# Loops on the engines written out as straight code in a one-core transformer kernel

## The chip, the cores and the metric

The kernel runs on one core of a Trainium2 chip. The metric is the device time of one execution in microseconds (us). A core has five engines with their own instruction streams: TensorE (PE, whose weight loads are shown apart as PEld), VectorE (DVE), ScalarE (ACT), GpSimd (POOL) and SyncE (SP, which issues DMAs). They meet only through semaphores.

## The reference

Sixteen sequences of 256 tokens of width 128 (4,096 tokens) go through four layers. Each layer adds to `x` a normalised attention and then a normalised feed-forward part:

```python
x = x + layernorm(attn(layernorm(x)))
x = x + layernorm(ffn(layernorm(x)))
```

The attentions are: a masked single-head one (L0a), one over 64 landmarks with six rounds of an iterative matrix inverse (L1a), and two with rotary positions and 16 heads of width 8 (L2a, L3a). The feed-forward parts are a gated one (L0f), one with 64 routed experts (L1f), one with 16 experts chosen by groups (L2f) and a ternary one with three hidden layers (L3f).

## The kernel before

The eight stages run one after the other, `x` staying in on-chip memory. Between two stages all engines meet. In a stage the tokens are cut into blocks: 8 blocks of 512 tokens, in L1a 16 blocks of 256. Every engine runs the same list of blocks with its own part of the work, and a block is software-pipelined: while block n is computed, block n+1 or n+2 is prepared and block n-1 is finished. Buffers come in pairs, so a block's parity `s` chooses the buffer, and a loop body holds two blocks, one of each parity.

The blocks are produced in three places. `blocks` (L62) writes the first and last block as straight code and runs those between in `eng.Fori` (a hardware loop), two per pass; it serves L0a, the four feed-forward stages, the SP queues that load the rotary stages' stacks, and the final store: 3 passes, so 2 jumps back, for 8 blocks. `bodies` in `rope_attention` (L1098) writes blocks -2, -1, 0, then loops over blocks 1 to 6 in 3 passes, then writes blocks 7 and 8 (block 8 only finishes block 7). `bodies` in `landmark_attention` (L1546) writes blocks -1 and 0, loops over 1 to 14 in 7 passes (6 jumps back), then writes 15 and 16.

Inside a loop the block number is a register. Semaphore counts that depend on it are worked out by the engine's sequencer with small register instructions, and `wait_apart` (L31) puts such a wait on an instruction of its own, followed by a semaphore increment; with a constant count there is neither.

Several tests read `isinstance(n, int)`. In `rope_attention`, `absent` (L1019) leaves out steps of blocks that don't exist only where n is a constant. Block 6 is a loop block, so it also prepares a block 8 that nobody uses: the steps `stats`, `norm` (L1442, L1443), `xT` (L1198), `q` and `k` (L1204), and `part` and `store` (L1294). A step that is absent is not free: `skip_filling` and `skip_emptying` (L967, L975) keep the ring's counts by a wait for the former user and an increment.

What sets the order: each engine runs its instructions in program order; the rotary stages' order is the list `STEPS` (L1002), the landmark stage's is the list of inverse rounds with the extra work of `AUX` (L1523) put between. In a rotary block the scores of half the heads read stacks that SP fills by 7 DMAs (L1339, L1342), which wait until the exps of the block before have read the stacks (L1333).

The lines named below: L1629 inverse matmuls of L1a; L1141 and L1153 score and exp matmuls of the rotary stages; L1202, L1208 and L1210 transposes and q and k matmuls; L144, L148, L175 and L179 statistics of the two norms; L333 the down projection of a feed-forward stage; L457 its hidden product.

Of the kernel before, what the change touches and what calls it, by code (L numbers as in the profile page):

```python
# [13 lines left out]
BATCHES, SEQ = 16, 256  # L14
# [10 lines left out]
def wait(eng, sem, count):  # L25

    if not (isinstance(count, int) and count <= 0):
        eng.wait_ge(sem, count)

def wait_apart(eng, sem, count, passed):  # L31

    eng.wait_ge(sem, count)
    if not isinstance(count, int):
        eng.sem_inc(passed, 1)
# [25 lines left out]
def blocks(eng, count, body):  # L62

    body(0, 0, True, False)
    with eng.Fori(0, (count - 2) // 2) as i:
        body(2 * i + 1, 1, False, False)
        body(2 * i + 2, 0, False, False)
    body(count - 1, (count - 1) % 2, False, True)

class Core:
# [18 lines left out]
class Stage:  # L91
# [13 lines left out]
    def sem(self, name):  # L105
        self.sems.append(self.nc.alloc_semaphore(f"{self.name}_{name}"))
        return self.sems[-1]
# [10 lines left out]
class Norms:  # L118
# [80 lines left out]
    def store(self, sp):  # L199

        def block(n):
            wait_apart(sp, self.yn_free, n + 3, self.core.sp_passed)
            at = bass.ds(self.tiles * n, self.tiles)
            sp.dma_start(self.core.out[:, at, :], self.core.x[:, at, :]).then_inc(self.core.stored, 16)

        count = TILES // self.tiles
        blocks(sp, count, lambda n, s, first, last: block(n))
        sp.wait_ge(self.core.stored, 16 * count)
# [22 lines left out]
def ffn_stage(nc, core, name, items, down, at, weights, prepare=None, router=None, final_bias=None,  # L231
# [6 lines left out]
    with ExitStack() as ctx:  # L238
# [50 lines left out]
        with nc.Block() as block:  # L289
            @block.tensor  # L290
            def _(pe):
# [77 lines left out]
                if route:  # L369
                    route.pe_logits(pe, 0, xnT[:, 0, :], xnT_done)  # L370
                    if first_expert == 0:
                        route.pe_transpose(pe, 0)
                blocks(pe, count, body)
                post_transpose(count - 1, (count - 1) % 2)

# [7 lines left out]
            def _(eng):  # L383
# [44 lines left out]
                if route:  # L428
                    route.act_exp(eng, 0)
                    if first_expert == 0:  # L430
                        route.act_copy(eng, 0, 0, item_full, 0, down_done, 0)
                blocks(eng, count, body)

            @block.vector
# [546 lines left out]
def rope_attention(nc, core, name):  # L981
# [13 lines left out]
    w, tiles, count, HALF = core.w, FFN_TILES, FFN_BLOCKS, HEADS // 2  # L995
# [47 lines left out]
    with ExitStack() as ctx:  # L1043
# [26 lines left out]
        stored = [sem(f"parts_of_{b}_stored") for b in range(2)]  # L1070
# [25 lines left out]
            return n - 1 if p == 0 and STEPS[i][1] == 1 and kind != "exp" else n  # L1096

        def bodies(eng, body):  # L1098
            for n in (-2, -1, 0):
                body(n, n % 2)  # L1100
            with eng.Fori(0, (count - 2) // 2) as i:
                body(2 * i + 1, 1)
                body(2 * i + 2, 0)
            body(count - 1, (count - 1) % 2)
            body(count, count % 2)

        def present(n, i):
            if isinstance(n, int) and n == count:
# [4 lines left out]
        with nc.Block() as block:  # L1113
            @block.tensor
            def _(pe):
# [116 lines left out]
                for signal, c in core.loaded(name):  # L1232
                    pe.wait_ge(signal, c)
                bodies(pe, body)

            @block.scalar
            def _(eng):
# [83 lines left out]
                for signal, c in core.loaded(name):  # L1321
                    eng.wait_ge(signal, c)
                bodies(eng, body)

            @block.sync
            def _(sp):
                core.weights.prefetch(sp, name)
                def load(n, s, b, h):

                    wait_apart(sp, stored[b], 16 * n + 16, core.sp_passed)
                    if not (isinstance(n, int) and n == 0):
                        wait(sp, *R.filling(n + 1, ("exp", b, 4 * h + 3)))  # L1333
                    run, part = HALF * SEQ, D * SEQ
                    for x in range(2):
                        for i in range(3):
                            base = scratch.offset + ((s * 2 + b) * 6 + 3 * x + (0 if x == 0 else i)) * part + h * HD * run
                            which = [part, 3] if x == 0 else [0, 3]
                            sp.dma_start(stack[b][x][3 * HD * i:3 * HD * i + 3 * HD, h * HALF:h * HALF + HALF, :],  # L1339
                                         bass.AP(scratch.tensor, base, [which, [1, HD * run]]))\  # L1340
                                .then_inc(loaded[b][h], 16)
                    sp.dma_start(stack[b][0][ROWS:ROWS + 3, h * HALF:h * HALF + HALF, :], fixed[:, 0, :, :])\  # L1342
                        .then_inc(loaded[b][h], 16)

                def body(n, s):
                    for b in range(2):
                        for h in range(2):
                            load(n, s, b, h)

                sp.wait_ge(stack_cleared, 1)  # L1350
                sp.wait_ge(pool_cleared, 2)
                for b in range(2):
                    for h in range(2):
                        sp.dma_start(stack[b][1][ROWS:ROWS + 3, h * HALF:h * HALF + HALF, :], fixed[:, 1, :, :])\
                            .then_inc(ones_loaded, 16)
                blocks(sp, count, lambda n, s, first, last: body(n, s))
                for b in range(2):
                    sp.wait_ge(stored[b], 16 * (count + 1))
                if stage.last:
                    norms.store(sp)  # L1360

            @block.vector
            def _(dve):
# [97 lines left out]
                for signal, c in core.loaded(name):  # L1461
                    dve.wait_ge(signal, c)
                bodies(dve, body)

            @block.gpsimd
# [36 lines left out]
def landmark_attention(nc, core):  # L1502
# [41 lines left out]
            step[0] not in front + back and 0 <= n < BATCHES  # L1544

    def bodies(eng, body):  # L1546
        body(-1, 1)
        body(0, 0)
        with eng.Fori(0, (BATCHES - 2) // 2) as i:
            body(2 * i + 1, 1)  # L1550
            body(2 * i + 2, 0)
        body(BATCHES - 1, 1)
        body(BATCHES, 0)

    with ExitStack() as ctx:
        stage = Stage(nc, ctx, core, name)
# [55 lines left out]
        with nc.Block() as block:  # L1612
            @block.tensor
            def _(pe):
# [115 lines left out]
                for signal, c in core.loaded(name):  # L1730
                    pe.wait_ge(signal, c)
                pe.wait_ge(cleared, 1)
                bodies(pe, body)

            @block.sync
# [6 lines left out]
            def _(eng):  # L1742
# [74 lines left out]
                for signal, c in core.loaded(name):  # L1817
                    eng.wait_ge(signal, c)
                eng.wait_ge(cleared, 1)
                bodies(eng, body)  # L1820

            @block.vector
            def _(dve):
# [96 lines left out]
                for signal, c in core.loaded(name):  # L1920
                    dve.wait_ge(signal, c)
                bodies(dve, body)

            @block.gpsimd
# [315 lines left out]
```

## Time and profile before

| | |
|---|---|
| median of 3 runs | 3148.09 us (3144.36 to 3148.14) |
| span of the profiled execution, first to last instruction | 3145.5 us |
| PE busy | 2639.5 us (84%) |
| DVE busy | 1774.8 us (56%) |
| ACT busy | 1227.0 us (39%) |
| POOL busy | 762.3 us (24%) |

The profiled execution's own time is told by its span alone; what lies around it is not shown, and the median of the runs is 2.6 us above that span. Busy time of PE is modelled at its ends and does not mean that PE is at its peak. "PEclk" is the share of the full TensorE clock that was granted. "<-issue" behind an idle time means that the engine waited for nothing that the profile shows.

### The profile page before, as it was taken

How to read it: one execution, taken by the hardware profiler on the slowest of the kernel's cores; microseconds unless marked ns; L12 is line 12 of the kernel's file. 1: busy time of each engine (PE TensorE's matmuls, PEld its weight loads, DVE VectorE, ACT ScalarE, POOL GpSimd, SP SyncE). 2: the span in 40 equal slices, each digit the busy share in tenths (PEclk: the TensorE clock that was granted, in tenths of full speed). 3: DMA queues.
4: the chain of work that ended last, by engine and by line, in shares of the span. 5: the costliest groups of instructions: out<-in, count | busy, mean ns of one | idle time of the engine just before them, and what ended most of it. 6: DMA issues, size and time to landing. Idle time of an engine off the chain costs nothing. (4 is left out here: it accounts for less than half of the span.)

```text
span 3145.5 us, 48565 instructions
## 1 busy us (share of the span) xinstructions
PE 2639.5 (84%) x15352; PEld 1661.7 (53%) x15352; DVE 1774.8 (56%) x4636; ACT 1227.0 (39%) x2219; POOL 762.3 (24%) x751
## 2 busy tenths in 40 slices
PE   6679999999999979999567777699975777779998
PEld 4437878878888864444234444344432444434443
DVE  7656666666665744544466665576655666622211
ACT  3324443443534424444144455233313454533332
POOL 2233444444444420000312121000012121110000
PEclk9899999999999989999778888899987888889999
DMA  1010000000000000000121211000011211200000
GB/s 48 7 38 1 2 2 2 1 1 2 1 2 1 1 14 1 0 0 0 51 83 60 70 68 49 14 1 1 1 37 69 75 64 62 74 1 7 7 7 7
DMA packets 57720, 73.11 MB, mean 23 GB/s; under 512 B 6616, under 2 KB 44696, under 8 KB 57040
## 3 DMA queue, kind: packets, MB, share of 16 engines
q1 hardware_dynamic: 26768, 54.67, 4.8%
q10 hardware_dynamic: 29952, 14.95, 1.7%
q8 instruction: 111, 1.82, 0.2%
q0 software_dynamic: 832, 1.21, 0.2%
q14 instruction: 57, 0.47, 0.0%
HBM read 53.51 MB, written 16.25 MB: 22 GB/s over the span
## 5 line engine op out<-in xcount | busy, mean ns | idle before, releaser
L1938 POOL TENSOR_TENSOR L1a_less_7A<-attention_weights,L1a_7A_and_z 128x512 f32<-128x512 f32 x192 | 242.0, 1273 | 299.8 <-ACT L1a_7A_and_z L1743 203.8
L314 PE MATMUL L3f_G<-L3f_hidden,ffn_weights 128*128 128x512 f32 x512 | 227.2, 597 | 12.6 <-DVE L3f_hidden L449 12.6
L1388 DVE TENSOR_REDUCE L3a_neg_max<-L3a_R 128x4 f32<-128x1024 f32 x128 | 154.9, 1220 | 111.9 <-PE L3a_R L1141 98.3
L1388 DVE TENSOR_REDUCE L2a_neg_max<-L2a_R 128x4 f32<-128x1024 f32 x128 | 155.0, 1220 | 110.8 <-PE L2a_R L1141 99.4
L1629 PE MATMUL L1a_G<-L1a_7A_and_z 128*128 128x128 f32 x1536 | 207.7, 280 | 10.0 <-ACT L1a_7A_and_z L1743 9.8
L1629 PEld LDWEIGHTS L1a_G<-L1a_7A_and_z 128*128 128x128 f32 x1536 | 192.1, 193 | 36.4 <-ACT L1a_7A_and_z L1743 18.4
L1845 DVE SCALAR_TENSOR_TENSOR L1a_C<-L1a_G,L1a_less_7A 128x512 f32<-128x512 f32 x192 | 131.5, 691 | 138.4 <-POOL L1a_less_7A L1938 84.5
L1629 PE MATMUL L1a_G<-L1a_C,L1a_7A_and_z 128*128 128x128 f32 x1536 | 201.5, 278 | 2.2 <-DVE L1a_C L1845 2.0
L1629 PE MATMUL L1a_G<-L1a_7A_and_z,L1a_D_quarter 128*128 128x144 f32 x1280 | 186.9, 290 | 16.9 <-DVE L1a_D_quarter L1849 16.8
L1629 PEld LDWEIGHTS L1a_G<-L1a_C,L1a_7A_and_z 128*128 128x128 f32 x1536 | 189.8, 192 | 16.2 <-DVE L1a_C L1845 6.7
L1629 PEld LDWEIGHTS L1a_G<-L1a_7A_and_z,L1a_D_quarter 128*128 128x128 f32 x1280 | 170.9, 191 | 43.1 <-DVE L1a_D_quarter L1849 29.0
L1260 ACT ACTIVATE L2a_expT<-L2a_R,zero 128x1024 f32<-128x1024 f32 x128 | 139.2, 1113 | 105.6 <-PE L2a_R L1153 96.7
L1260 ACT ACTIVATE L3a_expT<-L3a_R,zero 128x1024 f32<-128x1024 f32 x128 | 138.7, 1113 | 106.5 <-PE L3a_R L1153 97.6
L333 PE MATMUL L1f_Y<-L1f_hidden,ffn_weights 128*128 128x512 f32 x320 | 168.3, 607 | 13.7 <-DVE L1f_hidden L457 11.8
L314 PEld LDWEIGHTS L3f_G<-L3f_hidden,ffn_weights 128*128 128x128 f32 x512 | 96.6, 191 | 135.3 <-issue 111.7
L317 PE MATMUL L1f_G<-L1f_xnT,ffn_weights 128*128 128x512 f32 x320 | 164.8, 601 | 0.0
L457 DVE TENSOR_TENSOR L1f_hidden<-L1f_C,L1f_activated 128x512 f32<-128x512 f32 x128 | 88.5, 691 | 134.5 <-ACT L1f_activated L399 71.4
L1141 PE MATMUL L3a_R<-L3a_k_stack,L3a_q_stack 96*128 96x256 bf16 x512 | 92.5, 312 | 81.8 <-DMA L3a_q_stack<-L3a_fixed_rows 75.2
L1141 PE MATMUL L2a_R<-L2a_k_stack,L2a_q_stack 96*128 96x256 bf16 x512 | 93.5, 314 | 78.7 <-DMA L2a_q_stack<-L2a_fixed_rows 73.3
L449 DVE SCALAR_TENSOR_TENSOR L3f_hidden<-L3f_U,ffn_weights,L3f_activated 128x512 f32<-128x512 f32 x32 | 23.3, 745 | 235.7 <-ACT L3f_activated L399 235.5
L399 ACT ACTIVATE L2f_activated<-L2f_G,zero 128x512 f32<-128x512 f32 (+1 forms) x104 | 71.5, 687 | 213.8 <-PE L2f_C L324 198.2
L1849 DVE SCALAR_TENSOR_TENSOR L1a_D_quarter<-L1a_G,attention_weights 128x512 f32<-128x512 f32 x192 | 130.1, 689 | 34.6 <-PE L1a_G L1629 27.7
(445 smaller groups left out, 5451.2 us busy)
## 6 DMA issues: line engine op xcount, KB each, us to landing
L2a_q_stack<-L2a_scratch SPq DMA_DIRECT2D x96, 96.0 KB
L2a_k_stack<-L2a_scratch SPq DMA_DIRECT2D x96, 96.0 KB
L3a_q_stack<-L3a_scratch SPq DMA_DIRECT2D x96, 96.0 KB
L3a_k_stack<-L3a_scratch SPq DMA_DIRECT2D x96, 96.0 KB
L2a_scratch<-L2a_parts ACTq DMA_DIRECT2D x18, 384.0 KB, 4.0
L3a_scratch<-L3a_parts ACTq DMA_DIRECT2D x18, 384.0 KB, 4.1
ffn_weights<-in_L1f_w SPq DMA_DIRECT2D x2, 1024.0 KB, 6.8
ffn_weights<-in_L3f_h SPq DMA_DIRECT2D x2, 1024.0 KB, 7.4
```

The lines of the kernel that those rows point to most:

```text
L314: ins = pe.matmul(G[b][0:it.rows, :], w, hid[:, items[src].buffer, :], start=j == 0, stop=j == len(it.deep) - 1)
L317: ins = pe.matmul(G[b][0:it.rows, :], it.gate, xnT[:, s, :], start=True, stop=True)
L333: ins = pe.matmul(Y[:, :], w, hid[0:items[k].rows, items[k].buffer, :], start=j == 0, stop=j == len(down) - 1 and not more)
L399: eng.activation(out, G[b][0:it.rows, :], it.func, bias=core.zero[0:it.rows, :] if it.bias is None else it.bias, scale=1.0 if it.scale is ...
L457: ins = dve.tensor_tensor(out, C[b][0:it.rows, :], a, ALU.mult)
L1141: ins = pe.matmul(out[:, q, :], stack[b][0][:, h, at:at + 128], stack[b][1][:, h, :], start=True, stop=True)
L1260: eng.activation(P[:, j % 4, :, :, :], chunk[R.slot(step)][:, :].rearrange("p (h k t) -> p h k t", h=2, k=2), ACT.Exp, bias=core.zero[:, : ...
L1388: dve.tensor_reduce(nmax[:, b, c // 4, c % 2, at:at + 4], src, AX.X, ALU.max, negate=True).then_inc(R.emptied(step), 1)
L1629: ins = pe.matmul(out, lhsT, rhs, start=True, stop=True)
L1845: dve.scalar_tensor_tensor(C[:, at, :], src, 1.0 / 49.0, E[:, at, :], ALU.mult, ALU.add)\
L1849: dve.scalar_tensor_tensor(Dm[:, at, :], src, -0.25 / 7.0, matrix(W("thirteen_quarters")[:, :], 4), ALU.mult, ALU.add).then_inc(read[g], 1)
L1938: pool.tensor_tensor(E[:, 4 * g:4 * g + 4, :], matrix(W("fifteen")[:, :], 4), AZ[:, 4 * g:4 * g + 4, 0:128], ALU.subtract)\
```

## The change

`blocks` and both `bodies` become Python loops, so that every block is written out with a constant number. With constants, `wait_apart` adds no increments, `isinstance(n, int)` holds everywhere, and block 6 of the two rotary stages prepares nothing. The count that SP waits for at the end of a rotary stage falls by one block.

```diff
 def blocks(eng, count, body):
-    body(0, 0, True, False)
-    with eng.Fori(0, (count - 2) // 2) as i:
-        body(2 * i + 1, 1, False, False)
-        body(2 * i + 2, 0, False, False)
-    body(count - 1, (count - 1) % 2, False, True)
+    for n in range(count):
+        body(n, n % 2, n == 0, n == count - 1)
...
         def bodies(eng, body):
-            for n in (-2, -1, 0):
+            for n in range(-2, count + 1):
                 body(n, n % 2)
-            with eng.Fori(0, (count - 2) // 2) as i:
-                body(2 * i + 1, 1)
-                body(2 * i + 2, 0)
-            body(count - 1, (count - 1) % 2)
-            body(count, count % 2)
...
-                    sp.wait_ge(stored[b], 16 * (count + 1))
+                    sp.wait_ge(stored[b], 16 * count)
...
     def bodies(eng, body):
-        body(-1, 1)
-        body(0, 0)
-        with eng.Fori(0, (BATCHES - 2) // 2) as i:
-            body(2 * i + 1, 1)
-            body(2 * i + 2, 0)
-        body(BATCHES - 1, 1)
-        body(BATCHES, 0)
+        for n in range(-1, BATCHES + 1):
+            body(n, n % 2)
```

## Rows read from the trace of the kernel before

**Rows 1.** The page's part 1: span; busy time, share, instructions of each engine.

```profile
span 3145.5 us, 48565 instructions
PE 2639.5 (84%) x15352; PEld 1661.7 (53%) x15352; DVE 1774.8 (56%) x4636; ACT 1227.0 (39%) x2219; POOL 762.3 (24%) x751
```

**Rows 2.** Busy time by stretch, stages L1a and L2a: stretch, length, engines, PEclk, DMA.

```profile
223.90:1157.30 933.40, 857.79 (x7088) 754.12 (x7088) 576.30 (x1312) 386.98 (x1089) 408.72 (x374) 0.97 0.02 5
...
1531.10:1982.70 451.60, 320.12 (x2508) 190.86 (x2508) 283.57 (x613) 202.03 (x245) 101.08 (x82) 0.82 0.19 66
```

**Rows 3.** Busy time by stretch, L1a's blocks 1 to 3, 14, all 14.

```profile
312.55:366.36 53.81, 51.96 (x446) 46.06 (x445) 35.97 (x82) 24.10 (x68) 25.35 (x23) 1.00 0.01 2
366.36:422.78 56.42, 52.10 (x446) 46.03 (x444) 36.64 (x83) 24.11 (x68) 25.38 (x23) 1.00 0.01 2
422.78:480.75 57.97, 54.26 (x443) 47.95 (x444) 35.26 (x81) 24.10 (x68) 25.39 (x23) 0.94 0.01 1
...
1051.67:1105.41 53.74, 51.95 (x446) 46.06 (x445) 35.95 (x82) 24.10 (x68) 25.37 (x23) 1.00 0.01 1
sum 792.86, PE 741.37 PEld 655.84 DVE 503.29 ACT 337.45 POOL 355.29; mean PE 52.96 PEld 46.85 DVE 35.95 ACT 24.10 POOL 25.38
```

**Rows 4.** Line L1549, L1a's loop branches: ns min/median/max, first and last start.

```profile
L1549 PEldq COMPARE_BRANCH  x7: 83/3507/3718, 419.0 to 1104.3; - x7
...
L1549 DVEq COMPARE_BRANCH  x7: 50/56/62, 420.4 to 1105.7; - x7
```

**Rows 5.** PE in order of time behind a jump back in L1a: start, length.

```profile
422.78 1.04 PE L1629 MATMUL L1a_G<-L1a_K_diagonal 128*128 128x128 f32 x7 [2.53 <-issue]
...
425.66 2.17 PE L1629 MATMUL L1a_G<-L1a_K_diagonal 128*128 128x128 f32 x9 [1.84 <-issue]
```

**Rows 6.** Busy time by stretch, L2f's blocks 2 and 3.

```profile
2083.17:2124.69 41.52, 39.99 (x112) 17.35 (x110) 28.07 (x94) 13.58 (x19) 3.70 (x5) 1.00 0.00 1
2124.69:2168.18 43.49, 40.04 (x111) 17.36 (x110) 29.82 (x103) 13.47 (x19) 3.70 (x5) 1.00 0.00 1
```

**Rows 7.** In order of time behind a jump back in L2f.

```profile
2126.27 0.87 DVE L144 BATCH_NORM_STATS2 L2f_pre_stats<-x_all 128x6 f32 x4 [2.60 <-issue]
...
2131.66 1.12 PE L333 MATMUL L2f_Y<-L2f_hidden,ffn_weights 128*128 128x512 f32 x2 [2.51 <-DVE L2f_hidden L457]
```

**Rows 8.** PE's branches at lines L66 (all `blocks`) and L1101 (rotary loops).

```profile
L66 PEldq COMPARE_BRANCH  x15: 76/215/243, 52.9 to 3091.6; - x15
...
L1101 PEldq COMPARE_BRANCH  x6: 83/215/230, 1736.3 to 2739.9; - x6
```

**Rows 9.** Busy time by stretch, one loop block of L1f and of L0a.

```profile
1261.68:1305.96 44.28, 42.50 (x128) 18.53 (x126) 22.43 (x68) 18.91 (x26) 3.67 (x6) 1.00 0.00 1
...
66.79:79.85 13.06, 10.63 (x49) 7.61 (x48) 12.04 (x39) 5.62 (x14) 3.76 (x6) 0.87 0.00 0
```

**Rows 10.** DVE in order of time in L0a: a loop block, the last block.

```profile
77.98 0.38 DVE L179 BATCH_NORM_AGGREGATE L0a_post_mean_var<-L0a_post_stats 128x2 f32<-128x6 f32 x4 [0.16 <-DVE L0a_post_stats L175]
...
116.40 0.38 DVE L179 BATCH_NORM_AGGREGATE L0a_post_mean_var<-L0a_post_stats 128x2 f32<-128x6 f32 x4
```

**Rows 11.** PE in order of time in L2a: blocks 6 and 7.

```profile
1895.25 1.03 PE L1141 MATMUL L2a_R<-L2a_k_stack,L2a_q_stack 96*128 96x256 bf16 x4 [5.15 <-DMA L2a_q_stack<-L2a_fixed_rows]
...
1909.45 0.61 PE L1153 MATMUL L2a_R<-L2a_q_stack,L2a_k_stack 96*128 96x256 bf16 x4 [0.25 <-DVE L2a_v L1428]
...
1943.10 1.04 PE L1141 MATMUL L2a_R<-L2a_k_stack,L2a_q_stack 96*128 96x256 bf16 x4 [5.25 <-DMA L2a_q_stack<-L2a_fixed_rows]
...
1955.62 1.05 PE L1153 MATMUL L2a_R<-L2a_q_stack,L2a_k_stack 96*128 96x256 bf16 x8 [0.27 <-ACT L2a_expT L1260]
```

**Rows 12.** Groups by line in 1895 to 1911 us: PE's q and k matmuls.

```profile
L1208 PE MATMUL L2a_R<-L2a_xnT,attention_weights 128*128 128x512 f32 x4 | 2.1, 618 | 0.0
L1210 PE MATMUL L2a_R<-L2a_xnT,attention_weights 128*128 128x512 f32 x4 | 2.0, 592 | 0.0
```

**Rows 13.** The page's part 3, one queue of instructions: packets, MB, share of 16 engines.

```profile
q8 instruction: 111, 1.82, 0.2%
```

## The prediction

> **What bounds the kernel now.** I read the page's first part, then the table by stage, then each stage's blocks. PE is busy 84% of a span of 3145.5 us, no other engine more than 56% [rows 1]; so time that PE stands still is the first candidate. The table by stage shows two kinds of stage [rows 2]. In L1a PE is busy 857.79 of 933.40 us at a granted clock of 0.97; in L2a it is busy only 320.12 of 451.60 us at 0.82, so something else sets that stage's pace.
>
> For L1a the next view is busy time block by block [rows 3]. Every block has the same work, but not the same length: block 1, in the loop's first pass, takes 53.81 us, block 14, the last, 53.74 us; block 2, whose end is a jump back, takes 56.42, and block 3 behind the jump 57.97. In the last two, two things differ: PE is idle longer, and in block 3 it is also busy longer for the same matmuls (54.26 against 51.96 us) at a granted clock of 0.94 against 1.00. The view of the branch's own line says where this comes from [rows 4]: PE's branch takes 83 ns where it isn't taken and about 3.5 us at the six jumps, while DVE's takes 50 to 62 ns throughout. In order of time, PE stands idle behind the jump for 2.53 us and, a few matmuls later, for 1.84 us, both put down to "issue": it waited for no other engine [rows 5]. I read both as instructions that aren't there yet.
>
> L2f has the same sickness on another engine. Its block 2 takes 41.52 us and block 3, behind a jump, 43.49 us [rows 6]; behind the jump DVE stands 2.60 us for "issue", and PE then waits 2.51 us for DVE's hidden product [rows 7]. In all other loops PE's branches take at most 243 ns [rows 8], and the blocks of L1f, 44.28 us each, are nearly filled by PE's 42.50 [rows 9]. L0a is bound by DVE: 12.04 of 13.06 us [rows 9]. In the rotary stages PE waits over 5 us in each half-block for the 7 DMAs that fill a stack, and those wait for the exps before them [rows 11].
>
> **The change part by part.** *L1a's jumps.* The 14 loop blocks take 792.86 us [rows 3]. As straight code each should take what a block takes that has no jump at either end, the mean of 53.81 and 53.74 us: 14 x 53.775 = 752.85. The gain is 40.0 us, or 6.67 us for each of six jumps. It has two terms: blocks 2 and 3 together lose 56.42 + 57.97 - 2 x 53.78 = 6.8 us, of which 2.53 + 1.84 = 4.37 us are PE's idle time [rows 5] and (54.26 + 52.10) - 2 x 51.96 = 2.4 us are matmuls that take longer [rows 3], since the clock falls to its lower level (1.2 GHz) for a few us after PE stood still. If the idle time goes, nothing is left that would make the clock fall: in blocks 1 and 14 it was 1.00. What comes next in these blocks is PE itself, busy 51.96 of 53.81 us.
>
> The first pass and the blocks ahead of and behind the loop are already fetched in sequence, and no stall is seen there. Straight code only makes more of that. Queue 8 brought 111 packets of 16.4 KB [rows 13], which I take as PE's instructions; with every loop written out the text grows, but a packet of 16 KB each dozen us is little.
>
> *L2f's jumps.* Two jumps, each 43.49 - 41.52 = 1.97 us [rows 6]: 3.9 us. DVE's stall is longer (2.60), but DVE is busy only 29.82 of 43.49 us and catches up part of it; the block's difference is the price.
>
> *Jumps elsewhere* (L0a, L0f, L1f, L3f, the rotary stages, the queue of SP): PE's branch of at most 243 ns [rows 8] runs on the sequencer ahead of the matmuls. I take nothing; above that bound lie 15 + 6 branches x 0.24 = 5 us if none of it were hidden.
>
> The Trainium skill, page "Runtime: NRT & Kernel Launch", section "Instruction fetch mechanics", says that a taken branch whose target lies outside a window of two pages, of 256 instructions each, makes the sequencer fetch before it goes on. L2a alone has 2508 matmuls, so a body of two of its eight blocks is longer than that, and by that rule PE's jumps in L1f and both rotary stages would stall as L1a's do, six more stalls of 3.5 us, for a sum some 20 us larger. By rows 8 none of these jumps takes more than 243 ns, so the trace disagrees for these bodies, and the sum goes by the trace.
>
> *Waits set apart.* With constant counts the increments behind such waits go. In L0a DVE is the bound, and the aggregate of a norm starts 0.16 us after the statistics in a loop block, and at once in the block that is already written out [rows 10]. Two norms a block, six loop blocks, 0.12 to 0.16 us each: 1.4 to 1.9 us; I take 1.5. Elsewhere PE or the stack's DMAs hide DVE. The most that they could be worth in the rotary stages, if two such waits lay in each of 12 half-blocks of both stages at 0.16 us, would be 7.7 us; a half-block's cycle passes through DVE only at the row maxima, so I take nothing and keep some 3 us for the range.
>
> *The missing preparation in block 6.* In it go the transposes, q and k matmuls, the norm of 4 tiles and the store. It counts only where it lies in the cycle from scores to exps. In L2a, block 6's second half runs from 1895.25 to the last exps at 1909.45 + 0.61 = 1910.06: 14.81 us. Block 7 does the same without the preparation: 1943.10 to 1955.62 + 1.05 = 1956.67, 13.57 us [rows 11]. The difference, 1.2 us for each of two stages, is what I take: 2.4 us. From below the bound is zero (the rest hides behind the 5.15 us that PE waits for the stack anyway); from above it is PE's whole work on q and k in that stretch, 2.1 + 2.0 = 4.1 us [rows 12], 8.2 for both. The absent steps' waits and increments that keep the ring's counts go to PE's, DVE's and ACT's sequencers, all of them idle for some of this time. SP has fewer DMAs to wait for at the end, which nobody else waits for until the stage's end. Its own 7 DMAs stay as they are; with constants its first may start some 0.05 us earlier, which I count at nothing.
>
> The **sum**: 40.0 + 3.9 + 1.5 + 2.4 = 47.8 us. The profiled execution's span of 3145.5 becomes 3097.7; the median of the runs, 3148.1, stands 2.6 above that span, and so does the forecast: 3100.3, said as 3100.
>
> **The rivals.** *Only the standstill comes back.* If the lower clock in L1a's blocks hung on the number of blocks run without a pause, and not on the pause, the gain there would be 6 x 4.37 = 26.2 instead of 40.0 us: 3114. Against it: blocks 1 and 14 are at 1.00 [rows 3].
>
> *The rotary stages gain more.* All of q's and k's matmuls come back (8.2 instead of 2.4 us), and the increments are worth 3 us: 8.8 us more, 3091. For it: the cycle of scores, exps and stack is closed, and any delay on it counts fully. Against it: PE waits for the stack over 5 us in each half [rows 11].
>
> *The stalls come from the supply of instructions, not from the jump.* Then L1a's and L2f's blocks stay as they are, and only 1.5 + 2.4 = 3.9 us come back: 3144, which can't be told from no change (about 0.2%, or 6.3 us, is what a measurement of this kernel can tell). For it: the second idle time, 1.84 us, stands some matmuls behind the jump [rows 5]. Against it: the first pass is fetched just so and has none of them.
>
> *Slower.* Stages whose loops now repeat without a stall (L0a, L0f, L1f, L2a, L3a, L3f) must have new instructions brought in for every block. If fetching in sequence fell behind wherever a wait, a burst of DMAs or many short instructions meet a new page, each miss would cost what a jump in L1a costs PE's sequencer, 3.5 us [rows 4]. To turn the 47.8 us round it takes 14 misses; with 21, one for each jump that is cheap now [rows 8], it is 73.5 us lost against 47.8 gained: 3174. The rotary stages, where DMAs move 66 GB/s, are its likeliest place. Against it: their blocks written out already, and every first pass, show no such stall.
>
> **How the numbers follow.** The forecast with its small terms has a chance of 0.74; more from the rotary stages 0.13; only the standstill 0.08; the supply 0.03; slower 0.02. The time is the forecast's, 3100. The range goes down to 3088, the rotary rival with 3 us more for the branches that are hidden now, and up to 3110, two thirds of the way to the rival with the lower clock; it leaves out most of the last three cases, some 0.15 together. Faster by over 0.2% takes the first three cases, 0.95; no change the supply's 0.03; slower 0.02.
>
> **What would show it.** L1a's blocks at 53.7 to 53.9 us each, a granted clock of 1.00 in the stage, and no "issue" ahead of its inverse matmuls; L2f's blocks at 41.5 us. In L2a and L3a the second half of block 6 near 13.6 us. DVE's aggregate in L0a right behind the statistics. Queue 8 with some three times its packets or more, none of them ahead of an idle engine. The forecast is wrong if "issue" turns up in stages that had none, if L1a's clock stays at 0.97, or if L2f's PE still waits for DVE in blocks 3 and 5.

## The result, and the profile after

The changed kernel takes 3067.13 us (median), the kernel before 3146.23 us beside it: a ratio of 0.9751, 95% interval 0.9737 to 0.9764. That is 79 us less, where 48 were forecast; the measured time lies below the range. The sign and the largest term held, and a whole kind of cost was all but missing from the sum.

The page's first part and queue 8, which the prediction took as PE's instructions, in its third, after, to be read beside [rows 1, 13]:

```profile
span 3068.2 us, 42907 instructions
PE 2613.8 (85%) x15328; PEld 1651.5 (54%) x15328; DVE 1761.2 (57%) x4604; ACT 1221.2 (40%) x2211; POOL 746.9 (24%) x739
...
q8 instruction: 125, 2.05, 0.3%
```

The program issues 5,658 instructions fewer, and PE is busy 26 us less; half of that is L1a's, with the same 7,088 matmuls, where the clock no longer falls. Queue 8 brought 125 packets where it had brought 111, and within L1a even 57 where it had been 75: straight code costs little in fetches, since L1a's loop had been fetched again and again. That the queue is PE's fits: PE has 14,608 instructions in L1a after (matmuls, weight loads and its sequencer's own), which is 256 for each of the 57 packets.

Where the 77 us of the span come from is read from busy time by stage, each stage from its first instruction to the next stage's: stretch, length, then PE, PEld, DVE, ACT and POOL, PEclk and the DMAs' share and GB/s. Before, in the order L0a, L1a, L1f, L2a, L2f, L3a, L3f (L0f lies between the first two and is left out):

```profile
8.51:129.26 120.75, 82.33 (x384) 59.96 (x384) 97.28 (x320) 46.34 (x113) 30.64 (x42) 0.92 0.06 16
...
223.88:1157.83 933.95, 857.79 (x7088) 754.12 (x7088) 576.32 (x1312) 386.98 (x1089) 408.73 (x374) 0.97 0.02 5
1157.83:1531.11 373.28, 345.64 (x1008) 151.69 (x1008) 182.64 (x552) 150.08 (x207) 29.55 (x40) 0.97 0.01 3
1531.11:1983.78 452.67, 320.12 (x2508) 190.86 (x2508) 283.57 (x614) 202.03 (x245) 101.09 (x82) 0.82 0.19 66
1983.78:2341.32 357.54, 321.74 (x880) 141.09 (x880) 233.05 (x788) 107.13 (x151) 29.60 (x40) 0.97 0.01 3
2341.32:2792.67 451.35, 316.71 (x2508) 189.23 (x2508) 283.74 (x614) 201.59 (x245) 100.44 (x81) 0.82 0.19 66
2792.67:3142.48 349.81, 320.07 (x768) 140.42 (x768) 64.09 (x224) 104.82 (x128) 29.55 (x40) 0.98 0.02 5
```

The same of after:

```profile
8.25:126.87 118.62, 81.80 (x384) 60.41 (x384) 96.96 (x319) 46.31 (x113) 30.65 (x42) 0.92 0.06 18
...
220.30:1112.03 891.73, 844.53 (x7088) 742.98 (x7088) 574.19 (x1313) 387.26 (x1089) 409.02 (x374) 0.98 0.02 5
1112.03:1481.41 369.38, 344.84 (x1008) 155.05 (x1008) 182.55 (x552) 150.04 (x207) 29.54 (x40) 0.97 0.01 3
1481.41:1926.27 444.86, 314.55 (x2496) 188.11 (x2496) 278.41 (x598) 198.56 (x241) 93.20 (x76) 0.81 0.19 66
1926.27:2271.66 345.39, 317.50 (x880) 142.65 (x880) 232.73 (x788) 107.33 (x151) 29.63 (x40) 0.96 0.01 4
2271.66:2714.94 443.28, 311.90 (x2496) 186.11 (x2496) 278.52 (x597) 198.28 (x241) 92.54 (x75) 0.82 0.19 66
2714.94:3065.23 350.29, 323.20 (x768) 141.76 (x768) 63.90 (x224) 105.42 (x128) 29.56 (x40) 0.97 0.02 6
```

| stage | measured gain, us | forecast, us |
|---|---|---|
| L0a | 2.1 | 1.5 |
| L0f | 1.2 | 0 |
| L1a | 42.2 | 40.0 |
| L1f | 3.9 | 0 |
| L2a | 7.8 | 1.2 |
| L2f | 12.2 | 3.9 |
| L3a | 8.1 | 1.2 |
| L3f | -0.5 | 0 |

L1a came as told. The reader should look at what the forecast called zero: L1f, two thirds of L2f's gain, and most of the rotary stages' (L2a, L3a). In the rotary stages a difference of a few us between two traces proves little: among four traces in which they have the code of after (this one and three of the runs below that change other stages) L2a takes 442.71 to 444.86 us and L3a 438.10 to 443.28. By block, in busy time by stretch of after (a block of L1a, one of L1f, one of L2f, two of L3f):

```profile
364.44:417.97 53.53, 51.93 (x445) 46.06 (x444) 35.81 (x82) 24.10 (x68) 25.41 (x23) 1.00 0.01 2
...
1215.22:1258.85 43.63, 42.43 (x127) 19.11 (x126) 22.40 (x68) 18.90 (x26) 3.69 (x6) 1.00 0.00 0
2064.62:2104.70 40.08, 39.22 (x112) 17.56 (x110) 28.91 (x100) 13.58 (x19) 3.71 (x5) 1.00 0.00 1
2762.15:2803.76 41.61, 39.33 (x98) 17.37 (x97) 8.06 (x28) 13.17 (x16) 3.69 (x5) 1.00 0.02 7
2803.76:2847.07 43.31, 41.02 (x98) 17.95 (x97) 8.06 (x28) 13.16 (x16) 3.69 (x5) 0.96 0.02 6
```

L1f's blocks went from 44.28 [rows 9] to 43.63 us, and L2f's from 41.52 [rows 6] to 40.08, although in neither of those blocks of before had an engine stood still behind a jump. So something was saved in every loop block, not at the jumps.

What it was is seen in DVE in order of time. An instruction of L2f's router and the product that follows the router's piece, before and after:

```profile
2104.81 0.09 DVE L678 MATCH_VALUE_LOAD L2f_groups_left<-L2f_seek,L2f_group_best 128x8 f32 x1 [0.15 <-DVE L2f_seek L676]
...
2105.68 0.69 DVE L451 TENSOR_TENSOR L2f_activated_up<-L2f_U,L2f_activated 128x512 f32<-128x512 f32 x1 [0.23 <-DVE L2f_groups_left L678]
```

```profile
2085.96 0.09 DVE L675 MATCH_VALUE_LOAD L2f_groups_left<-L2f_seek,L2f_group_best 128x8 f32 x1
...
2086.63 0.69 DVE L448 TENSOR_TENSOR L2f_activated_up<-L2f_U,L2f_activated 128x512 f32<-128x512 f32 x1
```

Ahead of the first stands a wait set apart: the gap of 0.15 us that the prediction priced, but for L0a's norms alone. `wait_apart` also stands in the routers, behind some links of their chains. Ahead of the second stands no such wait, only an ordinary one whose count was worked out from a register, and the gap was 0.23 us. In it lies the arithmetic (line L441 in that stretch); it starts only when the router's last instruction is done, since in the program it stands behind the wait for it:

```profile
L441 DVEq ALU_OP  x1: 40/40/40, 2105.5 to 2105.5; - x1
```

How many such pieces of arithmetic there were is told by the groups of line L28 (`wait`), before; after, the line has none:

```profile
L28 PEldq ALU_OP  x1126: 32/32/36, 314.7 to 2737.9; - x188
L28 ACTq ALU_OP  x737: 35/35/44, 315.4 to 2740.0; - x185
L28 DVEq ALU_OP  x602: 40/40/45, 148.1 to 2738.4; - x151
```

### The profile page after: what moved, and what is told of

The parts are those of the page before. It is cut to its first block and busy times, and to the rows that moved or that the text cites. A ratio compares the mean times of both kernels' runs of the same rounds, so it can differ in the third digit from the quotient of the medians.

```text
span 3068.2 us, 42907 instructions
## 1 busy us (share of the span) xinstructions
PE 2613.8 (85%) x15328; PEld 1651.5 (54%) x15328; DVE 1761.2 (57%) x4604; ACT 1221.2 (40%) x2211; POOL 746.9 (24%) x739
## 5 line engine op out<-in xcount | busy, mean ns | idle before, releaser
L311 PE MATMUL L3f_G<-L3f_hidden,ffn_weights 128*128 128x512 f32 x512 | 230.6, 605 | 15.9 <-DVE L3f_hidden L446 15.9
L1616 PEld LDWEIGHTS L1a_G<-L1a_7A_and_z,L1a_D_quarter 128*128 128x128 f32 x1280 | 170.3, 190 | 42.1 <-DVE L1a_D_quarter L1836 27.9
```

The lines of the kernel that those rows point to most:

```text
L311: ins = pe.matmul(G[b][0:it.rows, :], w, hid[:, items[src].buffer, :], start=j == 0, stop=j == len(it.deep) - 1)
L1616: ins = pe.matmul(out, lhsT, rhs, start=True, stop=True)
```

## The experiments

Three questions: how much of the 79 us were jumps; what constant counts were worth, and on which engine; and what block 6 was. After the trace of the changed kernel, Theory A put 44 us of the 77 down to the jumps and the rest, some 33, to constant counts and to block 6, whose part it put at some 10.

**All counts from registers, without a jump.** Straight code, but blocks 1 to 6 (1 to 14) get their numbers from registers, one for each pass (`passes` holds them):

```diff
-    with eng.Fori(0, (count - 2) // 2) as i:
+    for i in passes:
         body(2 * i + 1, 1, False, False)
         body(2 * i + 2, 0, False, False)
```

> Every block is straight code, as in the change, but blocks 1 to 6 (1 to 14 in L1a) still get their numbers from registers, so every count is worked out by the sequencers, the waits set apart keep their increments, and block 6 still prepares a block 8. No jump is left. Theory A (the jumps cost what the blocks next to them showed, 40.0 us in L1a and 3.9 in L2f, and the rest of the 77 us gained comes from constant counts and from block 6): 44 us less than before, about 3102; blocks of L1a at 53.8, of L2f at 41.5, of L1f still at 44.3, half-blocks of L2a as before. Rival B (all of the gain comes from the loops' code being fetched again at each jump, in every stage): near the changed kernel plus block 6's preparation, 3070 to 3077; L1f's blocks at 43.6, L2f's at 40.1.

3105.63 us, ratio 0.9873 (0.9856 to 0.9889): 40.6 us less than before, 38.5 more than the changed kernel. By stage (L1a, L1f, L2a, L2f, L3a):

```profile
224.84:1120.51 895.67, 845.62 (x7088) 744.23 (x7088) 576.24 (x1312) 386.77 (x1089) 407.79 (x374) 0.98 0.02 5
1120.51:1494.40 373.89, 345.45 (x1008) 151.84 (x1008) 182.70 (x552) 149.99 (x207) 29.50 (x40) 0.97 0.01 3
1494.40:1946.50 452.10, 319.18 (x2508) 190.50 (x2508) 283.74 (x614) 202.06 (x245) 101.01 (x82) 0.82 0.19 67
1946.50:2300.24 353.74, 320.94 (x864) 141.10 (x880) 233.24 (x788) 107.28 (x151) 29.53 (x40) 0.96 0.01 4
2300.24:2755.59 455.35, 323.10 (x2508) 191.67 (x2508) 283.57 (x614) 202.03 (x245) 100.37 (x81) 0.80 0.19 66
```

Theory A holds. Without its jumps L1a is 38.3 us shorter than before and L2f 3.8, close to the prediction's 40.0 and 3.9; L1f and the rotary stages don't gain at all. Their whole gain, 8.35 us of L2f's and 3.9 of L1a's came with the constants and with block 6. (L3a is even 4 us longer here than before, at a clock of 0.80; the profiled execution took 4.7 us more than the median of its run, so little should be read into that.)

**Increments kept.** In the changed kernel:

```diff
     eng.wait_ge(sem, count)
-    if not isinstance(count, int):
-        eng.sem_inc(passed, 1)
+    eng.sem_inc(passed, 1)
```

> The changed kernel, but each wait set apart is again followed by its semaphore increment, in all blocks, the written-out ones too; counts are constants. Theory A1 (the increments are what constant counts save, 0.11 to 0.12 us each on DVE where it holds PE up): L0a's blocks go from 12.57 back to about 12.8 to 13.0, L1f's from 43.63 to 44.1, L2f's from 40.08 to 40.8; in all 10 to 15 us more, about 3080. Rival A2 (the sequencers' register arithmetic ahead of waits is what was saved): no change, 3067, L1f's blocks at 43.6, L2f's at 40.1.

3080.32 us, ratio 0.9789 (0.9773 to 0.9806): 13 us more than the changed kernel. L2f takes 350.20 us, 4.8 more than after, and its blocks 40.6 to 40.8; L0a's blocks go from 12.57 to 12.78; L1f's stay within 0.07 us of after. Stage L2f:

```profile
1935.00:2285.20 350.20, 319.12 (x864) 141.04 (x880) 232.88 (x789) 107.44 (x151) 29.64 (x40) 0.96 0.01 4
```

So A1 is right in L0a and where DVE's router is dense, and in L1f, whose blocks had lost 0.65 us, it is not: the increments are back there and the blocks stay short, which leaves the arithmetic ahead of ordinary waits (A2) as the price. Both exist. The 13 us are more than the increments of before had cost: here the written-out blocks have them too, 193 on DVE where there had been 148.

**DVE's counts in the feed-forward stages alone.** The added argument makes the numbers of blocks 1 to 6 registers again.

```diff
-                blocks(dve, count, body)
+                blocks(dve, count, body, True)
```

> The changed kernel, but in the four feed-forward stages DVE alone gets the numbers of blocks 1 to 6 from registers again, without a loop: its counts are worked out by its sequencer, and its waits set apart have their increments; PE, ACT and POOL keep constants. Theory D (DVE's register counts hold up its hidden products, and PE waits for these): L1f's blocks go from 43.63 back to 44.1 to 44.3, L2f's from 40.08 to 41.2 to 41.5, L0f's from 9.78 to 10.0; together 13 to 16 us more, 3080 to 3083. Rival (PE's own register counts, among them the wait set apart in its router step, are what the loops' blocks paid): at most 3 us more, 3070.

3075.69 us, ratio 0.9773 (0.9758 to 0.9788): 8.6 us more than the changed kernel, between the two expectations and nearer to D. L1f's blocks take 44.05 us, which is 0.42 of the 0.65 that they had lost, L2f's 41.14 to 41.39 of 41.52, L0f's 9.90 to 10.06. Most of it is paid through DVE; PE waits for its hidden products, as the prediction's own row showed for another cause [rows 7]. The increments came back together with the arithmetic here, so the run tells the engine and not which of the two. In stages L1f and L2f (L1f as a whole is only 1.1 us longer than after because its first block took 48.6 us in this trace and 50.0 after):

```profile
1111.59:1482.02 370.43, 343.64 (x1008) 154.27 (x1008) 182.69 (x552) 150.15 (x207) 29.53 (x40) 0.98 0.01 3
1926.30:2278.53 352.23, 321.94 (x880) 141.16 (x880) 232.77 (x788) 107.33 (x151) 29.61 (x40) 0.97 0.01 4
```

**Block 6 prepares again**, with constant counts:

```diff
-        return n + 2 >= count
+        return n + 2 > count
...
-                    sp.wait_ge(stored[b], 16 * count)
+                    sp.wait_ge(stored[b], 16 * (count + 1))
...
-                    has = not (isinstance(n, int) and m >= count)
+                    has = not (isinstance(n, int) and m > count)
```

> The changed kernel, but block 6 of the two rotary stages prepares a block 8 again, with constant counts. Theory A (in the half that lost q, k and the transposes the cycle is 3.4 us shorter, in the half that lost the parts and the store 1.4 us, as the restarts of PE behind the stack's DMAs stand in the two traces): 9.7 us more, about 3077. Rival (the prediction's 1.2 us for each stage, and the rest of the rotary stages' 16 us from constant counts): 2.4 us more, 3069.5.

3074.14 us, ratio 0.9770 (0.9756 to 0.9783): 7.0 us more than the changed kernel by the medians, though the intervals of the two ratios overlap. The halves of block 6 show it directly: PE's restarts behind the stack's DMAs, in order of time, in L2a from block 6 on, in the changed kernel and then in this one.

```profile
1842.09 1.04 PE L1133 MATMUL L2a_R<-L2a_k_stack,L2a_q_stack 96*128 96x256 bf16 x4 [5.39 <-DMA L2a_q_stack<-L2a_fixed_rows]
...
1864.44 1.03 PE L1133 MATMUL L2a_R<-L2a_k_stack,L2a_q_stack 96*128 96x256 bf16 x4 [4.09 <-DMA L2a_q_stack<-L2a_fixed_rows]
...
1885.01 1.04 PE L1133 MATMUL L2a_R<-L2a_k_stack,L2a_q_stack 96*128 96x256 bf16 x4 [3.99 <-DMA L2a_q_stack<-L2a_fixed_rows]
```

```profile
1842.72 1.04 PE L1133 MATMUL L2a_R<-L2a_k_stack,L2a_q_stack 96*128 96x256 bf16 x4 [5.12 <-DMA L2a_q_stack<-L2a_fixed_rows]
...
1868.56 1.03 PE L1133 MATMUL L2a_R<-L2a_k_stack,L2a_q_stack 96*128 96x256 bf16 x4 [3.81 <-DMA L2a_q_stack<-L2a_fixed_rows]
...
1890.40 1.03 PE L1133 MATMUL L2a_R<-L2a_k_stack,L2a_q_stack 96*128 96x256 bf16 x4 [5.15 <-DMA L2a_q_stack<-L2a_fixed_rows]
```

Without the preparation the first half, which had q, k and the transposes, takes 22.35 instead of 25.84 us, the second, which had the parts and the store, 20.57 instead of 21.84: 4.8 us in this stage, where the prediction had 1.2. In L3a the same two halves are 6.6 us shorter. The two stages as wholes differ by only 2.6 and 1.1 us between these two traces, since other halves of the same work differ too; against the mean of the four traces named above it is 3.5 and 3.4. So the 7.0 is good to a few us, and well above the forecast's 2.4.

**Counts from registers in the rotary stages, one engine at a time.** With block 6 taken off the 15.9 us that these two stages gained, constants are still worth some 9 us there. SP, DVE, PE, ACT, and then PE, ACT, DVE and POOL together got the numbers of blocks 1 to 4 (SP: 1 to 6) from registers.

> The changed kernel, but SP's queue of stack loads in the two rotary stages gets the numbers of blocks 1 to 6 from registers again: four waits set apart a block with their increments and register counts, on the path from the last exps to PE's restart. Theory S (these waits are the 0.35 us that each half-block lost): 6 to 12 us more, 3073 to 3079. Rival (they cost the 0.05 us each that the prediction counted at nothing, or hide): at most 2.4 us more, 3067 to 3069.5.

> The changed kernel, but DVE alone gets the numbers of blocks 1 to 4 of the two rotary stages from registers again. Theory V (DVE's register counts ahead of the row maxima and the split of q and k are what each half-block lost, 0.35 us of 16 half-blocks): 4 to 7 us more, 3071 to 3074. Rival (DVE is hidden here, as the prediction had it): at most 1 us more, 3068.

> The changed kernel, but PE alone gets the numbers of blocks 1 to 4 of the two rotary stages from registers again (no loop). Theory T (PE's sequencer, which works out a count for nearly every group of 4 or 16 matmuls, falls behind): with 8 of 12 blocks 5 to 8 us more than the changed kernel, 3071 to 3075. Rival (hidden on PE too, as on DVE and SP): at most 1.5 us more, 3064 to 3068.

> The changed kernel, but ACT alone gets the numbers of blocks 1 to 4 of the two rotary stages from registers again. Theory U (ACT's exps, which set when stacks come free, wait for counts): 5 to 8 us more, 3071 to 3075. Rival (hidden on ACT too): at most 1.5 us more, 3064 to 3068.

> The changed kernel, but PE, ACT, DVE and POOL all get the numbers of blocks 1 to 4 of the two rotary stages from registers again; SP and blocks 5 and 6 keep constants. Theory W (the price is there only when several engines pay it, or lies on PE or ACT): 5 to 8 us more, 3071 to 3075. Rival (register counts cost nothing here and the 12 us have another cause, such as where the loops' code or the other engines' timing puts the clock): at most 2 us more, 3064 to 3069.

| counts from registers on | us | ratio | interval |
|---|---|---|---|
| SP | 3065.28 | 0.9742 | 0.9728 to 0.9755 |
| DVE | 3064.54 | 0.9745 | 0.9732 to 0.9758 |
| PE | 3064.93 | 0.9747 | 0.9731 to 0.9763 |
| ACT | 3075.80 | 0.9781 | 0.9767 to 0.9794 |
| PE, ACT, DVE and POOL | 3077.43 | 0.9793 | 0.9780 to 0.9807 |

Three engines hide it and ACT doesn't: 8.7 us on ACT alone, 10.3 on PE, ACT, DVE and POOL together; POOL alone wasn't tried. On ACT it can only be the arithmetic: the increments behind waits set apart lie on DVE, SP and PE (148, 54 and 12 before), none on ACT. ACT's exps stand in the cycle of scores, exps and stack, and a count worked out ahead of an exp (0.035 us for one piece of arithmetic) is time that PE's next scores would wait for. That it is the exps, and not ACT's copies, is argued from their place in the cycle; the runs separate the engines only. L2a and L3a with ACT's counts from registers, each longer than in any of the four traces named above:

```profile
1478.80:1926.89 448.09, 315.70 (x2496) 189.23 (x2496) 278.61 (x598) 198.29 (x241) 93.16 (x76) 0.81 0.19 66
2272.26:2722.12 449.86, 316.63 (x2496) 188.53 (x2496) 278.38 (x597) 198.67 (x241) 92.51 (x75) 0.81 0.19 65
```

**PE alone in its loop in L1a.**

```diff
+        if eng.engine != nc.tensor.engine:
             for n in range(-1, BATCHES + 1):
                 body(n, n % 2)
+            return
+        body(-1, 1)
...
+        with eng.Fori(0, (BATCHES - 2) // 2) as i:
...
```

> The changed kernel, but PE alone runs blocks 1 to 14 of L1a in its loop again, two to a pass; all other engines keep straight code with constants. Theory A (PE's own jump costs 6.67 us, 4.4 of it standing still and 2.3 at the lower clock): 40 us more, about 3107, with PE idle for issue at six places. Rival (the jumps of the engines that feed PE, or their register counts, made the loop's blocks long): at most 5 us more, 3072.

3084.57 us, ratio 0.9816 (0.9795 to 0.9836): 17.4 us more than the changed kernel, which neither theory had. The waits of PE in L1a show why:

```profile
PE L1a_G L1625 <- issue: 14.9, 6, 2.7
```

Six jumps and six standstills, where the kernel before had twelve in 25.9 us, two behind each jump as in [rows 5]. So the price of a jump isn't fixed: the second standstill was missing. L1a's loop on PE hadn't changed; where it lies in the instruction stream had, since the code ahead of it was longer. (So had the other engines' code; the runs with the loop's head laid by hand, below, separate the two.)

**Four blocks to a pass in L1a**, twelve blocks, two jumps:

```diff
+        with eng.Fori(0, 3) as i:
+            for j in range(1, 5):
+                body(4 * i + j, j % 2)
```

> The changed kernel, but L1a runs blocks 1 to 12 in a loop of four blocks a pass on all engines: two jumps back instead of six, with register counts in 12 blocks. Theory A (a fixed price for each jump): 2 x 6.67 = 13.3 us more, 3080, plus what register counts cost in 12 blocks, at most 3 us. Rival (the price grows with the length of the body, or lies in register counts): 26 to 40 us more, 3093 to 3107.

3076.78 us, ratio 0.9787 (0.9769 to 0.9805): 9.7 us more than the changed kernel, with one standstill for each of two jumps, where the theory had 13.3 with two. The price goes with the number of jumps; a body twice as long made it no higher.

```profile
PE L1a_G L1621 <- issue: 5.4, 2, 2.8
```

**The jump announced** at the top of each pass, in L1a on all engines:

```diff
-        with eng.Fori(0, (BATCHES - 2) // 2) as i:
+        with NC[0].Fori(0, (BATCHES - 2) // 2, engines=[eng.engine], hint_back_edge=True) as i:
```

3120.45 us, ratio 0.9922 (0.9904 to 0.9940): 26.8 us less than before by the medians. L1a itself, the only stage that was edited, takes 912.22 us, 21.7 less than before; the rest lies in stages with unchanged code. So a good half of L1a's 40 comes back. PE's group of the loop's line, and L1a's blocks 2 and 3:

```profile
L1552 PEldq COMPARE_BRANCH  x7: 88/436/473, 418.8 to 1076.3; - x7
```

```profile
366.14:419.85 53.71, 51.94 (x445) 46.05 (x444) 35.92 (x82) 24.07 (x68) 25.32 (x23) 1.00 0.00 1
419.85:475.36 55.51, 51.98 (x445) 46.05 (x444) 35.93 (x82) 24.07 (x68) 25.33 (x23) 1.00 0.01 1
```

PE's branch takes 0.44 us where it took 3.5 [rows 4], and the block that ends with it is as long as straight code; in the block behind it PE still stands once, for 1.4 to 2.2 us. The jump costs because the instructions at its target aren't there: announced, they are.

**The place of the loop's head.** The kernel before with its loops, PE's head in L1a at slot 0, 200 and 236 of a page of 256 instructions (a packet of queue 8, by the count above):

```diff
+        with nc.Fori(0, (BATCHES - 2) // 2, engines=[eng.engine], head_slot=head(eng)) as i:
```

In the first two the heads of DVE's loop in L1a and of PE's and DVE's loops in the stages of the common loop were laid as well, PE's at the same slots and DVE's at 0 and 100; in the third PE's alone, in L1a.

> The kernel before with all its loops, but the first instruction of PE's loop in L1a, and of PE's and DVE's loops in all stages that use the common loop, is laid at slot 0 of a page of 256 instructions. Theory P (where the loop's head lies in its page decides how many standstills follow a jump: one if a whole page is ahead of PE, two if the next page comes soon): the second standstill of 1.84 us in L1a and the lower clock behind it go, PE idle for issue at 6 places and not 12, L1a 18 to 22 us shorter, 3126; L2f perhaps 4 us shorter too. Rival (two standstills belong to a jump of a loop with this body wherever it lies, and the single one with PE's loop alone came from the other engines' straight code): no change in L1a, 3147.

> As the kernel with heads at the start of a page, but PE's heads at slot 200 of 256 and DVE's at slot 100. Theory P: two standstills for each jump in L1a again, the second after some 56 instructions and no shorter than before: L1a at 930 to 940 us, 3147. Rival (placement is nothing): L1a as with slot 0, whatever that is.

> The kernel before, but the first instruction of PE's loop in L1a is laid at slot 236 of a page of 256, so that 20 instructions stand ahead of the next page; slot 200, with 56, had shown one standstill for each jump. Theory P (a second standstill comes where PE's work up to the page's end is shorter than the next fetch, some 3 us): 12 standstills for issue in L1a, the stage at 930 to 935 us, 3145. Rival (the second standstill has another cause): 6 standstills, L1a at 917 us, 3130.

| slot of PE's head | us | ratio | interval |
|---|---|---|---|
| 0 | 3126.10 | 0.9936 | 0.9921 to 0.9951 |
| 200 | 3128.60 | 0.9947 | 0.9932 to 0.9962 |
| 236 | 3145.04 | 0.9996 | 0.9987 to 1.0006 |

PE's waits for issue in L1a, slot 0, 200 and 236 in turn:

```profile
PE L1a_G L1637 <- issue: 15.4, 6, 2.8
```

```profile
PE L1a_G L1637 <- issue: 15.3, 6, 2.8
```

```profile
PE L1a_G L1630 <- issue: 24.3, 13, 2.9
```

At slot 0 theory P's 3126 came. At slot 200 its number was wrong: with 56 instructions up to the page's end there was still one standstill for each jump. At slot 236, with 20, the second is back (the 13th stands where the loop is entered) and the kernel is as slow as before. So corrected P holds, with the change between 20 and 56 instructions in this loop. L1a takes 916.9 us at slot 0 and 933.6 at slot 236: some 17 us of the 40 that the change brings in L1a hung on where the loop happened to lie.

No version beat the changed kernel beyond the intervals; those with register counts on SP, DVE or PE in the rotary stages are level with it.

## Why the prediction was wrong, point by point

**L1a's jumps**: right. 40.0 forecast, 38.3 by straight code with register counts, 42.2 with constants. Its two terms held: no wait for issue is left, and the blocks stand at 1.00. So the rival in which only the standstill comes back fell. What the prediction didn't know is that the second standstill is a matter of place. The 42.2 has 3.9 of constants in it, of which the prediction had nothing.

**L2f's jumps**: right, 3.9 forecast, 3.8 measured (357.54 to 353.74 with register counts). The sign that it gave for L2f, blocks at 41.5 us, is what register counts without a jump show (41.15 to 41.74); with constants they take 40.08.

**Jumps elsewhere**: right at nothing. The Trainium skill, page "Runtime: NRT & Kernel Launch", section "Instruction fetch mechanics", would have had L1f's and the rotary stages' jumps stall too; L1f without jumps, at 373.89 us against 373.28, shows that they don't, so trace and page differ for these bodies. What the page says of code in sequence, that crossing a page is mostly hidden, the changed kernel bears out: it has 14 packets more and no wait for issue in L1a. The prediction's sign of three times the packets was wrong: it counted the longer text, and not that L1a's loop had been brought in anew for each pass.

**Waits set apart**: this is the step that failed, in the words "Elsewhere PE or the stack's DMAs hide DVE". It has two errors. First, only the norms' two waits a block were counted, where L1f's and L2f's routers have more; L2f pays 4.8 us when the increments alone come back, L1f's blocks hardly any. The cover that the prediction named wasn't there, since PE waited for DVE's hidden products in L1f too (11.8 us in the trace of before, 8.8 in that of after), of which the prediction had no row. Second, only the increment was priced. The arithmetic ahead of every register count was told of in the kernel's description and then left out of the sum, although there were 2,465 such instructions on PE, ACT and DVE at one line alone. Measured: about 8.6 us on DVE in the feed-forward stages, 8.7 on ACT in eight of the twelve rotary loop blocks (about all that these stages gained beside block 6, some 9), 3.9 in L1a, on no engine in particular. The forecast had 1.5 for all of it. For the rotary stages the prediction did look at DVE and SP, rightly as it turned out, and not at ACT.

**Block 6's preparation**: right in its mechanism, mis-sized: 2.4 us forecast, some 7.0 measured. The step is the comparison of block 6 with block 7 [rows 11]. Block 7's half ran at a granted clock of 0.64 against block 6's 0.90, so its matmuls were longer, and that hid most of what the missing work saved. Block 6 and block 7 of before, then block 6 of after, from the same restart to the same last exps:

```profile
1895.25:1910.06 14.81, 14.38 (x104) 9.13 (x108) 10.75 (x25) 4.77 (x7) 3.72 (x4) 0.90 0.09 37
1943.10:1956.67 13.57, 12.43 (x84) 7.38 (x88) 8.09 (x21) 3.87 (x6) 1.22 (x2) 0.64 0.01 2
```

```profile
1842.09:1853.40 11.31, 10.49 (x92) 6.75 (x96) 8.10 (x21) 3.76 (x6) 1.22 (x2) 0.85 0.13 50
```

At 0.85 the half without its preparation takes 11.31 us: 3.5 less than block 6 had taken and 2.3 less than the yardstick. The upper bound, 4.1 us a stage from q's and k's matmuls [rows 12], was near the truth; and the parts and the store, which the other half lost, shortened that one by 1.3 us in L2a, which the sum didn't have at all. (The half that the prediction calls block 6's second is its first: q and k stand in it. And PE waits some 5 us for the stack in the first half of a block only; in the second halves of the loop it is 3.5 to 4.2.)

**The rivals**: "the rotary stages gain more", at 3091, went the right way: it has 11.2 us there, and 15.9 came, though by ACT's arithmetic and not by the increments. No rival had the gain in L1f, in L2f beside its jumps, or the constants' part of L1a. The supply of instructions and the slower case didn't come.

**L3f** hides a gain and gives it back. Its blocks fell from 42.14 to 41.61 us, but two of them take 43.31. PE in order of time, behind the wait of two neighbouring blocks of after:

```profile
2772.03 3.70 PE L311 MATMUL L3f_G<-L3f_hidden,ffn_weights 128*128 128x512 f32 x8 [2.27 <-DVE L3f_hidden L446]
...
2813.65 5.40 PE L311 MATMUL L3f_G<-L3f_hidden,ffn_weights 128*128 128x512 f32 x8 [2.28 <-DVE L3f_hidden L446]
```

The same eight matmuls take 1.7 us longer in the second, whose block has a granted clock of 0.96 against 1.00. The pause ahead of them is as long in both, so its length alone doesn't decide it. Before, PE's waits for these products were split between two places in a block (0.96 and 1.72 us) and no block was that long. That the single longer pause lets the clock fall now and then is argued from this, not tried.

Left open: of the 77 us, 42.1 are the jumps, 7.0 block 6, 9 the constants in the rotary stages, 8.6 DVE in the feed-forward stages and 3.9 the constants in L1a. The other 6 or so aren't pinned to an engine: about 2 are L0a's gain, part of which the increments gave back; the rest lies in the feed-forward stages, where PE's own counts are a candidate.

## What to carry to other kernels

A register count isn't one cost but two, an increment behind a wait set apart and arithmetic ahead of every wait; count both per block for each engine, and look for the engine whose output the bound engine waits for: that one pays. When two blocks are compared to price missing work, compare their granted clocks first. Not every jump costs a standstill: in the kernel before PE's did in L1a and DVE's in L2f, and the others didn't, so look at the idle time behind each engine's jump before writing a loop out. Where straight code isn't wanted, announcing the jump (21.7 us in L1a) or laying the loop's head at the start of a page (17.1) brought back about half of the 40.

## What the runs showed of the hardware

The same jump on the same loop cost PE one or two standstills, 15.4 or 24.3 us over L1a, by nothing but the slot of the loop's first instruction. On DVE in L2f the place mattered too: with its head at slot 0 the blocks behind a jump took 41.4 us, at slot 100 they took 43.2 to 43.3, as before [rows 6] (PE's heads were laid in these runs as well). But a laid head costs too: it is reached by a branch of its own, and as DVE entered the loop at slot 0 it stood 2.4 us for issue and that block took 43.3 us instead of 41.7. PE's branch fell from 3.5 to 0.44 us where the jump was announced.

On PE which jumps stand still goes with the body's length, counted in instructions, the sequencer's own included, between two branches in the trace of before: L1a's 1,901 stood still at each jump, those of the rotary stages (1,369), of L1f (561) and shorter ones at none, and so they did in the runs with laid heads. No run changed a body's length across that limit. On DVE the place decides: in the trace of before L2f's 359 stood still, and L1a's 303 and the rotary stages' 277 didn't; with L2f's head at slot 0 it stood at neither jump, and L2a's 277, which that run had moved along with the code ahead of it, stood 4.0 us at both.
